# The fold of gamma and the mean into the attention weights, moved from the second stage to the first

## What was changed

The three parts of the fold become steps of the first stage: parts 0 and 1 behind the step RA, part 2 behind the step M 3. They are no longer called in the item loop. Gamma and beta are loaded at the kernel's start, between the second stage's weights and the attention weights. The tiles and semaphores of the fold are allocated ahead of the first stage; the body of the fold is unchanged.

```diff
@@ class FoldedWeights
-    def __init__(self, c, staged, lo, s_staged):
+    def __init__(self, c, staged, s_staged):
...
+        self.s_land, self.s_step, self.s_hi = c.sem("gamma_landed"), c.sem("w3_step"), c.sem("w3_hi")
+
+    def split_into(self, c, lo):
+        self.hi, self.lo = c.sb("w3_hi", [P, W3], F32R), lo
         self.beta_hi, self.beta_lo = ...
-    def signal_by(self, c):
...
@@ def routed_ffn
-        FOLD_AT = (4, 7, 10)
-        folded.signal_by(c)
...
-        @block.sync
-        def _(sp):
-            sp.wait_ge(prep.s_turned, 1)
-            folded.load(sp, gamma_dram, beta_dram)
...
-                if n in FOLD_AT:
-                    folded.fold(dve, FOLD_AT.index(n))
@@ def mamba, steps
             yield "RA", 0
+            yield "FOLD", 0
+            yield "FOLD", 1
             yield "EL", 0
...
             yield "M", 3
+            yield "FOLD", 2
             for t in range(NT):
                 yield "Y", t
@@ def mamba, VectorE
+                if what == "FOLD":
+                    folded.fold(dve, t)
@@ def two_layers
             sp.dma_start(w2[:, :], w2_dram).then_inc(w2_landed, 16)
+            folded.load(sp, gamma_dram, beta_dram)
             sp.dma_start(w3[:, :], w3_dram).then_inc(w3_landed, 16)
...
+        folded = FoldedWeights(Core(nc, whole, "fold"), w3, w3_landed)
...
-        folded = FoldedWeights(third, w3, w3_lo, w3_landed)
+        folded.split_into(third, w3_lo)
```

More of the change, by code:

```diff
@@ L630 @@
     QK = WV // 512
-    def __init__(self, c, staged, lo, s_staged):
+    def __init__(self, c, staged, s_staged):
         self.staged, self.s_staged = staged, s_staged
-        self.hi, self.lo = c.sb("w3_hi", [P, W3], F32R), lo
         self.mean = c.sb("w3_mean", [P, KH * 2 * H3, 1])
@@ L640, in __init__ @@
         self.beta_row = c.sb("beta_row", [1, 2 * H3, D3])
+        self.s_land, self.s_step, self.s_hi = c.sem("gamma_landed"), c.sem("w3_step"), c.sem("w3_hi")
+    def split_into(self, c, lo):
+        self.hi, self.lo = c.sb("w3_hi", [P, W3], F32R), lo
         self.beta_hi, self.beta_lo = (c.sb(f"beta_{part}", [1, 2 * H3, D3], F32R) for part in ("hi", "lo"))
-    def signal_by(self, c):
-        self.s_land, self.s_step, self.s_hi = c.sem("gamma_landed"), c.sem("w3_step"), c.sem("w3_hi")
     def load(self, sp, gamma_dram, beta_dram):
@@ L1198, with routed_ffn @@
 LATE2 = 9
-def routed_ffn(nc, block, former, x, ident, half, entry, after, staged, w_hi, w_lo, down, route_const, folded, gamma_dram, beta_dram):
+def routed_ffn(nc, block, former, x, ident, half, entry, after, staged, w_hi, w_lo, down, route_const, folded):
     with ExitStack() as ctx:
@@ L1563, in mamba @@
 def mamba(nc, block, x, x_dram, ident, half, carry, carry_dram, after, w_dram, w2, w2_hi,
-          w2_lo, down, w2_landed, route_const, prefetch):
+          w2_lo, down, w2_landed, route_const, folded, prefetch):
     with ExitStack() as ctx:
@@ L2241, in prefetch_w2_w3 @@
             sp.dma_start(w2[:, :], w2_dram).then_inc(w2_landed, 16)
+            folded.load(sp, gamma_dram, beta_dram)
             sp.dma_start(w3[:, :], w3_dram).then_inc(w3_landed, 16)
             route_const.load(sp, bias2_dram)
+        folded = FoldedWeights(Core(nc, whole, "fold"), w3, w3_landed)
         former = mamba(nc, block, x, x_dram, ident, half, carry, carry_dram, two_in, w1_dram, w2, w2_hi, w2_lo,
-              down, w2_landed, route_const, prefetch_w2_w3)
+              down, w2_landed, route_const, folded, prefetch_w2_w3)
         third = Core(nc, whole, "third")
         experts = ExpertWeights(w4, w4_lo, third.sb("w4_hi", [P, W4], F32R), w4_landed, third.sb("router", [P, KH, E4]), third.sem("router_landed"))
-        folded = FoldedWeights(third, w3, w3_lo, w3_landed)
-        former = routed_ffn(nc, block, former, x, ident, half, two_in, three_in, w2, w2_hi, w2_lo, down, route_const, folded, gamma_dram, beta_dram)
+        folded.split_into(third, w3_lo)
+        former = routed_ffn(nc, block, former, x, ident, half, two_in, three_in, w2, w2_hi, w2_lo, down, route_const, folded)
         def prefetch_w4(sp):
```

## The program it belongs to

```python
x = x + _layernorm(_L0_attn_ref(_layernorm(x), ...))   # a Mamba-style chunked scan (first stage)
x = x + _layernorm(_L0_ffn_ref(_layernorm(x), ...))    # shared expert + 16 routed experts (second stage)
x = x + _layernorm(_L1_attn_ref(_layernorm(x), ...))   # squared attention (third stage)
x = x + _layernorm(_L1_ffn_ref(_layernorm(x), ...))    # top-p experts (fourth stage)

# in the third: heads of D = 16 features
q = (hidden_states @ Wq.T).reshape(b, t, H, D)
k = (hidden_states @ Wk.T).reshape(b, t, H, D)
q = _feature_map(q, gamma, beta)      # layer_norm(q * gamma + beta) over D
k = _feature_map(k, gamma, beta)
```

## The kernel as it stood

| what | value |
|---|---|
| time, median of 3 runs | 256.06 us (255.84 to 256.11) |
| the profiled execution's own time | 256.15 us |
| its span (slowest core) | 254.4 us |
| spans of the 8 cores | 252.7 to 254.4 us |
| busy, share of the span | PE 90%, DVE 67%, ACT 62%, POOL 53% |
| item loop of the second stage, VectorE's products | 74.0 to 108.4 us |
| load of the attention weights: issue, kilobytes, time to landing | 4.82 us, 1024 KB, 20.0 us |
| gamma and beta, as loaded in the second stage | 8 KB each, 2.2 and 2.6 us to landing |
| GpSimd's low part of h in the loop (L1302) | 14 of 1330 ns |

### Profiler output for the unedited kernel

How to read it: one execution, slowest core, us unless ns; L and a number is a source line. 1 busy time by engine, 2 the same in 40 slices (tenths; PEclk the granted TensorE clock), 3 DMA queues, 4 the chain that set the end, 5 groups by cost and what they waited for, 6 DMA issues and landing times.

```text
span 254.4 us, 4334 instructions; the slowest of 8 cores (252.7 to 254.4 us)
## 1 busy us (share of the span) xinstructions
PE 230.2 (90%) x1535; PEld 190.4 (75%) x1535; DVE 170.3 (67%) x360; ACT 156.9 (62%) x307; POOL 134.9 (53%) x172
## 2 busy tenths in 40 slices
PE   7999999997899994989898999989999699999971
PEld 7888778886476663668576554668999699999970
DVE  3984593878678999777475332583548876777764
ACT  6559777227457884785247988745776167456521
POOL 5146393456139765568760545576546175586202
PEclk9999999999999998999999999999999999999998
DMA  6996000000000000005996000000007427330001
GB/s 169 335 326 233 1 3 0 0 3 0 3 3 0 1 0 0 1 3 129 303 340 221 0 0 3 1 3 0 1 3 249 135 115 243 116 138 3 1 0 41
DMA packets 3333, 19.88 MB, mean 78 GB/s; under 512 B 1008, under 2 KB 1264, under 8 KB 2032
## 3 DMA queue, kind: packets, MB, share of 16 engines
q1 hardware_dynamic: 3312, 19.61, 24.3%
HBM read 19.34 MB, written 0.26 MB: 77 GB/s over the span
## 4 chain that ended last, share of the span: by engine, by line
PE 61%; DVE 18%; ACT 8%; POOL 6%; issue 5%; POOLq 1%; DVEq 0%; ACTq 0%
PE ffn_bank L83 7%; PE ffn_bank L85 7%; PE ffn_bank L84 7%; PE attn_bank L83 5%; PE attn_bank L96 4%; PE attn_bank L85 4%; PE attn_bank L84 3%; PE ffn_bank L96 3%; PE attn_bank L1142 3%; PE attn_bank L1124 3%; POOL all_w_lo L324 2%; POOL ffn_h_lo L1302 2%; DVE ffn_square_up L1427 2%; DVE ffn_pair L490 2%; DVE ffn_h L521 1%
## 5 line engine op out<-in xcount | busy, mean ns | idle before, releaser
L85 PE MATMUL ffn_bank<-ffn_xT_hi,all_w_lo 128*128 128x256 f32 (+2 forms) x136 | 39.4, 290 | 0.0
L324 POOL TENSOR_TENSOR all_w_lo<-all_w,third_w_hi 128x512 fp32r<-128x512 f32 x16 | 22.4, 1433 | 14.9 <-ACT third_w_hi L320 14.9
L324 POOL TENSOR_TENSOR all_w_lo<-all_w,ffn_w_hi 128x512 fp32r<-128x512 f32 x16 | 22.0, 1408 | 13.3 <-ACT ffn_w_hi L320 13.3
L439 ACT ACTIVATE ffn_h_hi<-ffn_h 128x512 fp32r<-128x512 f32 x16 | 10.1, 632 | 28.2 <-DVE ffn_h L521 28.2
L85 PEld LDWEIGHTS ffn_bank<-ffn_xT_hi,all_w_lo 128*128 128x128 f32 (+1 forms) x136 | 25.4, 187 | 0.5
L1302 POOL TENSOR_TENSOR ffn_h_lo<-ffn_h,ffn_h_hi 128x512 fp32r<-128x512 f32 x14 | 18.6, 1330 | 10.3 <-ACT ffn_h_hi L1358 10.2
L83 PE MATMUL ffn_bank<-ffn_xT_hi,ffn_w_hi 128*128 128x256 f32 x64 | 18.4, 287 | 2.0 <-DVE ffn_h L521 2.0
L894 POOL TENSOR_TENSOR attn_at<-attn_at,attn_tri 128x256 f32<-128x256 f32 (+1 forms) x12 | 10.9, 917 | 17.4 <-ACT attn_at L953 17.4
L524 DVE TENSOR_TENSOR ffn_h_lo<-ffn_h,ffn_h_hi 128x512 fp32r<-128x512 f32 x16 | 11.7, 733 | 11.2 <-ACT ffn_h_hi L439 11.2
L83 PE MATMUL ffn_bank<-ffn_xT_hi,third_w_hi 128*128 128x256 f32 x64 | 18.3, 286 | 0.3 <-POOL all_w_lo L324 0.3
L84 PE MATMUL ffn_bank<-ffn_xT_lo,third_w_hi 128*128 128x256 f32 x64 | 18.1, 283 | 0.0
(11 more groups left out here) (376 smaller groups left out, 765.3 us busy)
## 6 DMA issues: line engine op xcount, KB each, us to landing
all_w<-w SPq DMA_DIRECT2D x8, 1536.0 KB, 8.9
all_w<-w SPq DMA_DIRECT2D x1, 3216.0 KB, 18.1
attn_staged<-w SPq DMA_DIRECT2D x3, 512.0 KB, 7.7
all_w<-w SPq DMA_DIRECT2D x1, 1024.0 KB, 20.0
all_x<-x SPq DMA_DIRECT2D x2, 256.0 KB, 3.6
attn_staged<-w SPq DMA_DIRECT2D x1, 280.0 KB, 5.2
out<-all_x SPq DMA_DIRECT2D x2, 128.0 KB, 1.7
all_carry<-carry SPq DMA_DIRECT2D x1, 0.5 KB, 8.6
```

Source lines behind the costliest of these rows:

```text
L85: return pe.matmul(out, w_lo, x_hi, start=False, stop=stop, skip_group_check=True)
L324: return eng.tensor_tensor(self.lo[:, at, cols], self.staged[:, at, cols], self.hi[e % len(self.hi)][:, cols], ALU.subtract)
```

## On the chip

The edit saved 0.62% of the run time.

| | before | after |
|---|---|---|
| time, median of 8 runs | 256.16 us (255.51 to 257.0) | 254.5 us (253.77 to 255.59) |
| ratio, 95% interval | | 0.9938 (0.9917 to 0.9959) |
| spans of the 8 cores, profiled execution | 252.7 to 254.4 us | 250.6 to 253.2 us |

A forecast was written before the change was run, and what follows sets the result against it. TensorE was taken to bound the second stage's item loop. Loop gain 0.62 + 0.51 + 3.19 + 1.7 = 6.0 us, less 0.5 for GpSimd and 0.5 for the first stage, gives 5.0: from 256.06 to 251.0 us, range 249.8 to 252.8.

The forecast's parts named there:

- The limit of the loop: Second stage's item loop: TensorE bounds it with seven matmuls of about 0.23 us, some 1.6 us per item.
- The first two parts: Item loop, after items 4 and 7: gate and up matmuls wait 0.62 and 0.51 us, counted as gain.
- The third part: Item loop: its three instructions hold VectorE from 94.25 to 98.20 us; matmuls wait 3.19 us, counted as gain.
- The slow clock: Item loop, after the last idle stretch: TensorE at granted clock 0.75 over 6.80 us, another 1.7 us of gain.
- The next limit: Item loop: GpSimd, with low parts of h at 1.33 us each, may keep about half a microsecond.
- The first stage: VectorE's two idle gaps, 4.11 and 4.12 us, take the fold; weights land about 25 us; charged 0.5 us.
- The way to a slower end: Broadcasts delay the attention weights, VectorE waits in order, first stage slips 7 us, about 257.2 us; slower: chance 0.04.

## Looking back

### Why the prediction was wrong

The forecast was 251.0 us (249.8 to 252.8); measured were 254.5 us. The direction was right. Two terms were mis-sized: the loop gave back 2.5 us instead of 6.0 (less 0.5 that GpSimd was to keep), and the first stage took 0.9 to 1.1 us instead of 0.5.

**The limit of the loop (wrong).** The prediction took TensorE as the limit, at 1.6 us an item, and counted every stop of TensorE as time that the change gives back. Without the fold the loop runs at 5.38 us per three items, 1.79 us each, and it still does so (5.37 or 5.38 us) when two of the seven matmuls of an item are left out. In the traces ScalarE and VectorE pass the square and the relu to each other, and each waits for the other within three items; that this exchange sets the pace is argued from these waits, as no run sped up either engine. An engine that is 97% busy in a stretch (22.22 of 23.00 us) was not the one that set its pace.

**The first two parts (mis-sized).** They were counted at the 0.62 and 0.51 us for which TensorE stood behind them. With them in the loop three items took 5.58 and 5.63 us instead of 5.38, so they cost 0.20 and 0.25 us: VectorE has some 0.7 us of waiting in three items (0.26 + 0.16 + 0.26), and it caught up.

**The third part (mis-sized, read from one core).** It was counted at the 3.19 us for which TensorE stood behind it. That was core 2, the slowest one, where a copy of 512 elements took 1.53 us beside a GpSimd subtraction that began 6 ns ahead of it; on the other cores it took 0.41 or 0.42 us, and items 10 to 13 took 7.17 to 7.63 us instead of 8.44. Against 5.38 us without the fold, that is 3.06 us on core 2, near the forecast, but 1.8 us on most cores. With the attention weights loaded ahead of the second stage's, so that they land early, the third part alone put back into the loop raised the time by 2.0 us (253.36 to 255.38). This is the main part of what the change brings.

**The slow clock (wrong).** A quarter of 6.80 us, 1.7 us, was booked as a gain. Both the size and the gain missed. Behind the third part the clock fell on four of eight cores only, and cost 0.9 us there (items 10 to 16 in 13.40 to 13.44 us instead of 12.54 or 12.55 on cores with the same copy of 0.4 us); on three others it fell at the end of the loop. After the change it falls at the end of the loop on seven of eight cores, behind waits of 0.69 and 0.92 us, makes the last down products start 0.43 us apart instead of 0.23, and costs 0.5 to 1.1 us. With the early load of the attention weights it fell there on three cores. With those waits filled by unused matmuls, on top of the early load, the clock held on all cores and the time fell by another 0.65 us, from 253.36 to 252.71.

**The next limit (no effect).** GpSimd was given half a microsecond as the next limit. In the changed kernel it waits 0.35 to 0.78 us for ScalarE ahead of each low part of h; that it does not set the pace is read from these waits, and no run changed its work.

**The first stage (mis-sized).** The prediction put the landing at about 25 us, from the trace of core 2, the earliest of all cores before the change (issue at 4.82 us, 20.0 us to landing; another core had 5.20 and 22.6). After the change the weights are issued 0.9 to 2.5 us later by core, behind the two broadcasts, and VectorE found them at 25.0 to 29.4 us; from issue to landing they took 18.6 to 22.8 us, about as before (19.8 to 22.6). Up to about 27 us the gaps take it up. Beyond that the first stage slips, by 1.6 us on core 0 against the same core before (44.44 against 42.81 us at the gating product), and the metric is the slowest core. With the attention weights loaded ahead of the second stage's the time was 253.36 us, so the late landing costs 1.1 us (0.9 by the ratios to the kernel before). The fold itself did fit: the third part took 1.75 us there (41.84 to 43.59), less than the 2.5 us expected. The way to a slower end that the prediction named, a stage that slips because VectorE stands in order behind the late weights, is what happened, at 1.6 us on core 0 and not 7. (Its 257.2 us does not come out of its own terms: 256.06 - 6.0 + 0.5 + 7 is 257.6 us.)

**The sum.** Third part -2.0, first two -0.5 (not clear of noise), landing +1.1: -1.4 us, against -1.7 measured. That the sum nearly closes is no check of its terms: they are steps from one kernel to the next, and the rest is that the kernel before had 255.88 us along with these runs and 256.16 along with the change. The rounds of the loop are the independent count: 0.20 + 0.25 + 1.8 = 2.25 us of the 2.5.

The main cause of the gain is the third part's 2.0 us taken out of the loop. The main cause of its smallness is a loop that TensorE does not bound, at 5.38 us per three items with seven matmuls an item and with five, so that it gave back 2.5 us and not 5.5; the second is a load that lands late on some cores, 0.9 to 1.1 us.

### What to carry to other kernels

To price work taken out of a loop, look at how long a few rounds with it take against the rounds without it, on several cores; the stop of the busiest engine behind it is no price, since other engines may set the pace and catch up. Work that is moved ahead of its data's landing has to be read against the latest core's landing, not the profiled one's, and the load's place in the queue belongs to the move. A stretch of slow clock behind a wait is not the wait's alone: the next wait can bring it back.

### What the runs showed of the hardware

A VectorE operation on 128 x 16 elements (beta minus its mean) took 1.24 or 1.25 us in the item loop on every core and 0.16 us in the first stage. In the loop GpSimd was at work on the low part of h at that time; in the first stage, behind the third part's first instruction, GpSimd was idle. Core 0 of the kernel before, GpSimd and then VectorE:

```profile
95.45 3.21 POOL L1302 TENSOR_TENSOR ffn_h_lo<-ffn_h,ffn_h_hi 128x512 fp32r<-128x512 f32 x2 [1.00 <-ACT ffn_h_hi L1358]
```

```profile
95.83 1.24 DVE L672 SCALAR_TENSOR_TENSOR third_beta<-third_beta_mean,third_beta 128x16 f32<-128x16 f32 x1
97.11 0.41 DVE L674 COPY third_beta_row<-third_beta 1x512 f32<-1x512 f32 x1
```

The first of these two subtractions took 1.60 us, where it takes 1.30 elsewhere in the loop, and ended at 97.05 us; the small operation ended at 97.07. The Trainium skill, page "SBUF — State Buffer", section "SBUF: two separate sides", states that VectorE and GpSimd share a pair of ports that one of them holds for a whole instruction when VectorE has two inputs in SBUF and GpSimd reads there too, while the other waits. By that rule the small operation waits for the GpSimd one, and the two ends above, 0.02 us apart, agree.

The copy behind it, of 512 elements, shows how one core came to stand apart. On core 2 GpSimd's second subtraction began 6 ns ahead of the copy: the subtraction took 1.26 us and the copy 1.53. On the other cores the copy began first, by up to 7 ns (on core 5 both carry the same nanosecond), and took 0.41 or 0.42 us, and the subtraction 1.54 or 1.55. So the 8.44 us of core 2 went with a few nanoseconds in the start of two operations.

The same load from the same place in the queue landed 18.6 to 22.8 us after its issue on the eight cores of one execution. Which core was latest changed: core 0 in the changed kernel (29.4 us), core 3 in the one with five matmuls an item (29.2 us), whose loads are the same.
